# First chunk of a gated recurrent block: where normalized token blocks lie, and when the first weights are issued

**Profile.** How to read it: one execution, slowest core, us unless ns; L and a number is a source line. 1 busy time by engine, 2 the same in 40 slices (tenths; PEclk the granted TensorE clock), 3 DMA queues, 4 the chain that set the end, 5 groups by cost and what they waited for, 6 DMA issues and landing times.

```text
span 1371.4 us, 18533 instructions; the slowest of 8 cores (1369.3 to 1371.4 us)
## 1 busy us (share of the span) xinstructions
PE 1345.8 (98%) x6400; PEld 617.7 (45%) x6400; DVE 726.8 (53%) x695; ACT 756.8 (55%) x811; POOL 181.0 (13%) x334
## 2 busy tenths in 40 slices
PE   3999999999999999999999999999999999999999
PEld 2444444444444444444444444444444444444444
DVE  4664177754286227774437614767444740576633
ACT  2756578744175567683436557876434655778300
POOL 4111110111011110111111111101111111101110
PEclk9999999999999999999999999999999999999999
DMA  9788977679662322248874232235876223223574
GB/s 222 141 190 173 181 151 153 144 133 184 176 176 78 102 71 81 63 62 157 189 187 136 78 100 81 70 66 82 155 184 187 77 81 103 71 81 51 84 134 128
DMA packets 57594, 170.08 MB, mean 124 GB/s; under 512 B 7712, under 2 KB 7712, under 8 KB 57504
## 3 DMA queue, kind: packets, MB, share of 16 engines
q0 software_dynamic: 35328, 100.68, 38.2%
q1 hardware_dynamic: 22176, 68.22, 15.6%
HBM read 181.46 MB, written 34.60 MB: 158 GB/s over the span
## 4 chain that ended last, share of the span: by engine, by line
PE 98%; DMA 1%; SPq 0%; issue 0%; ACT 0%; POOL 0%; DVE 0%; ACTq 0%; POOLq 0%; DVEq 0%
PE pb L324 97%; DMA xa<-xt 1%; PE pb L347 1%; PE pb L337 0%; SPq L850 0%; POOL xtn L777 0%; ACT xn L574 0%; ACT xn L571 0%; DVE xa L504 0%; SPq L848 0%; POOL ring L801 0%; ACTq L567 0%; DVEq L503 0%; POOLq L774 0%; POOLq L786 0%
## 5 line engine op out<-in xcount | busy, mean ns | idle before, releaser
L324 PE MATMUL pb<-y,ring 128*128 128x512 bf16 x2304 | 497.9, 379 | 0.0
L324 PEld LDWEIGHTS pb<-y,ring 128*128 128x128 bf16 x2304 | 225.4, 98 | 271.8
L324 PE MATMUL pb<-xn,ring 128*128 128x512 bf16 x1536 | 335.2, 381 | 1.4 <-ACT xn L571 1.4
L324 PEld LDWEIGHTS pb<-xn,ring 128*128 128x128 bf16 x1536 | 150.6, 98 | 183.5 <-issue 4.4
L324 PE MATMUL pb<-xs,ring 128*128 128x512 bf16 x1024 | 226.2, 379 | 0.0
L449 DVE SCALAR_TENSOR_TENSOR tmp<-u,cv,tmp 128x1024 f32<-128x1024 bf16 x96 | 123.3, 1284 | 118.0 <-ACT tmp L630 112.9
L324 PE MATMUL pb<-gg,ring 128*128 128x512 bf16 x768 | 170.0, 379 | 0.0
L324 PEld LDWEIGHTS pb<-xs,ring 128*128 128x128 bf16 x1024 | 100.2, 98 | 120.8
L439 DVE SCALAR_TENSOR_TENSOR xs<-xn,cv,sh 128x1024 bf16<-128x1024 bf16 x32 | 41.1, 1284 | 207.1 <-ACT sh L609 207.1
L625 ACT ACTIVATE u<-pb 128x1024 bf16<-128x1024 f32 x48 | 49.2, 1025 | 165.9 <-PE pb L324 165.9
L467 DVE TENSOR_TENSOR_SCAN tmp<-al,sc,tmp 128x1024 f32<-128x1024 f32 x48 | 112.8, 2351 | 7.5 <-DVE tmp L463 6.2
(11 more groups left out here) (73 smaller groups left out, 1029.9 us busy)
## 6 DMA issues: line engine op xcount, KB each, us to landing
xa<-x SPq DMA_DIRECT2D x32, 512.0 KB, 10.4
out<-xa SPq DMA_DIRECT2D x31, 512.0 KB, 6.1
xt_sb<-xt SPq DMA_DIRECT2D x27, 512.0 KB, 7.1
ring<-lwi_s POOLq DMA_DIRECT2D x36, 384.0 KB, 3.4
ring<-lwg_s POOLq DMA_DIRECT2D x36, 384.0 KB, 3.4
ring<-wo POOLq DMA_DIRECT2D x32, 384.0 KB, 7.4
ring<-wi_s POOLq DMA_DIRECT2D x36, 256.0 KB, 3.3
ring<-wg_s POOLq DMA_DIRECT2D x36, 256.0 KB, 3.0
```

What stands on the lines that cost most here:

```text
L324: mm = e.matmul(psum[n % 4][:, h * HT:(h + 1) * HT], w[:, k * 128:(k + 1) * 128], moving(k, h), start=(k == 0), stop=(k == nk - 1))
```

**Timings so far.**

| what | measured |
|---|---|
| median time; the profiled execution's own time, its span | 1373.59; 1372.92, 1371.4 us |
| TensorE busy, whole span; share of the chain that ended last | 1345.8 us (98%); 98% |
| TensorE busy in 0 to 12.6, 12.6 to 25, 25 to 37, 37 to 60 us | 0.00, 4.10, 10.67, 23.00 us |
| statistics of one block on VectorE: two halves together, then merging | 1.29, 0.21 us |
| statistics begin, blocks 0, 1, 4, 5, 6, 7 (each behind its load) | 6.85, 9.18, 15.45, 17.28, 20.12, 22.74 us |
| reciprocal on VectorE; normalization of one block on GpSimd | 0.16; 1.19 us |
| weight blocks 0 to 3 issued | 7.37, 12.52, 16.06, 20.49 us |
| weight blocks 0 to 3 stored again (the store waits for the landing) | 16.92, 21.53, 24.49, 26.42 us |
| ScalarE eviction of one block of tokens | 1.02 us |

**Task.**

```python
xn = layernorm(x)                                   # over the 1024 channels
u, gate = xn @ Wi.T, xn @ Wg.T                      # 1536 channels
v = causal_conv4(u) + conv_b
ig, rg = sigmoid(v @ lru_Wi.T + bi), sigmoid(v @ lru_Wg.T + bg)
alpha = exp(-8 * softplus(lam) * rg)
h = scan(h_t = alpha * h_{t-1} + sqrt(1 - alpha**2 + 1e-6) * ig * v)
k = square(relu(shift_mix(xn, mu_k) @ W_k.T))
r = sigmoid(shift_mix(xn, mu_r) @ W_r.T)
out = x + (gelu(gate) * h) @ Wo.T + r * (k @ W_v.T)
```

**Patch.** In the first chunk the normalized block b goes into columns of `y` (free until the convolution writes it), so that eight blocks have a place each. VectorE takes each block's reciprocal alone, behind the next block's statistics, and GpSimd computes the bias itself. ScalarE takes three deviations ahead of each eviction. TensorE transposes five blocks ahead of the first group and the rest one group earlier; blocks 4 to 7 use two pairs of banks in turn instead of one. GpSimd issues weight blocks 0, 1 and 2 ahead of normalizations 5, 6 and 7 (behind the landing of token blocks 6 and 7), and blocks 3 to 6 behind all eight.

```diff
-LN_FIRST = ((0, 1), (1, 3), (3, 5), (5, 7), (7, 8))
...
-    def normal(b):
+    def normal(c, b):
+        if c == 0:
+            return y[:, b * D:(b + 1) * D]
...
-        return banks[:, 1:4:2]
+        lo = 1 + 4 * (b % 2)
+        return banks[:, lo:lo + 3:2]
...
         def transpose_first(b):
             normalized(e, 0, b)
-            if b >= 5:
-                e.wait_ge(a_ev, b)
-            elif b >= 2:
+            if b >= 2:
                 e.wait_ge(a_ev, b - 1)
...
-        for b in range(4):
+        for b in range(5):
             transpose_first(b)
...
                     if first == 1:
-                        transpose_first(4)
+                        transpose_first(5)
                     elif first == 2:
-                        transpose_first(5)
                         transpose_first(6)
-                    elif first == 3:
                         transpose_first(7)
...
     def vector_program(e):
+        def reciprocal_first(b):
+            e.wait_ge(a_sd, b + 1)
+            e.reciprocal(rstd[:, b:b + 1], sd[:, b:b + 1]).then_inc(v_rs, 1)
...
-            if c > 0:
+            if c == 0 and b > 0:
+                reciprocal_first(b - 1)
...
-        for lo, hi in LN_FIRST:
-            deviation(0, lo, hi)
-            for b in range(lo - 2, hi - 2):
-                if b >= 0:
-                    evict_first(b)
-        evict_first(NB - 2)
-        evict_first(NB - 1)
+        for b in range(NB):
+            deviation(0, b, b + 1)
+            if b >= 3:
+                evict_first(b - 3)
+        for b in range(NB - 3, NB):
+            evict_first(b)
...
         def normalize_first(b):
-            e.wait_ge(v_ln, ln_set(0, b))
-            if b >= N_XTN:
-                e.wait_ge(p_t, b - N_XTN + 1)
-            e.tensor_scalar(normal(b), tokens(0, b), rstd[:, b:b + 1], nmr[:, b:b + 1],
+            e.wait_ge(v_rs, b + 1)
+            e.tensor_scalar(nmr[:, b:b + 1], mv[:, 2 * b:2 * b + 1], rstd[:, b:b + 1], -1.0,
+                            ALU.mult, ALU.mult).then_inc(g_nm, 1)
+            e.wait_ge(g_nm, b + 1)
+            e.tensor_scalar(normal(0, b), tokens(0, b), rstd[:, b:b + 1], nmr[:, b:b + 1],
                             ALU.mult, ALU.add).then_inc(g_xtn, 1)
+        for b in range(NB):
+            if b == 5:
+                e.wait_ge(d_f[6], 16)
+                first_weights(0)
+            elif b > 5:
+                e.wait_ge(d_f[7], 16)
+                first_weights(b - 5)
+            normalize_first(b)
+        for m in range(3, RING):
+            first_weights(m)
```

More of the change, by code:

```diff
@@ L174, in build_program @@
     g_id = sem("g_id")
+    g_nm = sem("g_nm")
     g_xtn = sem("g_xtn")
@@ L278, in first_banks @@
             return banks[:, lo:lo + 2]
-        return banks[:, 1:4:2]
+        lo = 1 + 4 * (b % 2)
+        return banks[:, lo:lo + 3:2]
     def ln_set(c, b):
-        sets = LN_SETS if c else LN_FIRST
-        n = [lo <= b < hi for lo, hi in sets].index(True) + 1
-        return n if c == 0 else len(LN_FIRST) + len(LN_SETS) * (c - 1) + n
+        if c == 0:
+            return b + 1
+        n = [lo <= b < hi for lo, hi in LN_SETS].index(True) + 1
+        return NB + len(LN_SETS) * (c - 1) + n
     def xn_landed(e, c, h):
@@ L337, in transpose_first @@
                 mm = e.matmul(first_banks(b)[:, j // 4, j % 4, :],
-                              normal(b)[:, j * 128:(j + 1) * 128], ident[:, :],
+                              normal(0, b)[:, j * 128:(j + 1) * 128], ident[:, :],
                               start=True, stop=True)
@@ L347, in transpose @@
                 mm = e.matmul(psum[n % 4][:, j * 128:(j + 1) * 128],
-                              normal(b)[:, j * 128:(j + 1) * 128], ident[:, :],
+                              normal(c + 1, b)[:, j * 128:(j + 1) * 128], ident[:, :],
                               start=True, stop=True)
@@ L411, in stats @@
                            ).then_inc(v_bs, 1)
-            if c > 0:
+            if c == 0 and b > 0:
+                reciprocal_first(b - 1)
+            elif c > 0:
                 e.wait_ge(a_sd, ln_set(c - 1, b))
-                e.wait_ge(v_ln, ln_set(c - 1, b))
+                if c == 1:
+                    e.wait_ge(g_nm, b + 1)
+                else:
+                    e.wait_ge(v_ln, ln_set(c - 1, b) - NB)
             e.wait_ge(v_bs, 2 * i + 2)
@@ L422, in scales @@
             e.wait_ge(a_sd, ln_set(c, lo))
-            if c > 0:
-                for b in range(lo, hi):
-                    normalized(e, c - 1, b)
+            for b in range(lo, hi):
+                normalized(e, c - 1, b)
             e.reciprocal(rstd[:, lo:hi], sd[:, lo:hi]).then_inc(v_rs, 1)
@@ L511, in vector_program @@
         e.wait_ge(v_ms, 5)
-        due = []
         for b in range(NB):
             stats(0, b)
[L516 to L519, removed]
+        reciprocal_first(NB - 1)
         for c in range(NCH):
@@ L555, in normalize @@
         def normalize(c, b):
-            e.wait_ge(v_ln, ln_set(c, b))
+            e.wait_ge(v_ln, ln_set(c, b) - NB)
             if b >= N_XTN:
                 e.wait_ge(p, NG * (c - 1) + pair_done(p_t_of(c - 1, "t", b - N_XTN)))
-            else:
-                e.wait_ge(p_t, NB)
-            e.activation(normal(b), tokens(c, b), AF.Identity,
+            e.activation(normal(c, b), tokens(c, b), AF.Identity,
                          bias=nmr[:, b:b + 1], scale=rstd[:, b:b + 1]
@@ L773, in normalize_first, with first_weights @@
         def normalize_first(b):
-            e.wait_ge(v_ln, ln_set(0, b))
-            if b >= N_XTN:
-                e.wait_ge(p_t, b - N_XTN + 1)
-            e.tensor_scalar(normal(b), tokens(0, b), rstd[:, b:b + 1], nmr[:, b:b + 1],
-                            ALU.mult, ALU.add).then_inc(g_xtn, 1)
+            e.wait_ge(v_rs, b + 1)
+            e.tensor_scalar(nmr[:, b:b + 1], mv[:, 2 * b:2 * b + 1], rstd[:, b:b + 1], -1.0,
+                            ALU.mult, ALU.mult).then_inc(g_nm, 1)
+            e.wait_ge(g_nm, b + 1)
+            e.tensor_scalar(normal(0, b), tokens(0, b), rstd[:, b:b + 1], nmr[:, b:b + 1],
+                            ALU.mult, ALU.add).then_inc(g_xtn, 1)
+        def first_weights(m):
+            nm, j, _ = WORDER[m]
+            e.dma_start(wview(0, nm, j), w_in[nm].ap()[j * 128:(j + 1) * 128, :]
+                        ).then_inc(d_w[m], 16)
+        for b in range(NB):
[8 more added lines that the diff above has]
+            first_weights(m)
         for c in range(NCH):
@@ L783, in gpsimd_program @@
                 s = wslot(c, m)
[L784 to L794, removed]
+                if i < RING:
+                    continue
+                cb_, mb = divmod(i - RING, NW)
+                n = WORDER[mb][2]
+                if mb >= NKEPT:
+                    n = p_t_of(cb_, *n)
+                e.wait_ge(p, NG * cb_ + pair_done(n))
+                if cb_ == 0 and mb < NKEPT:
+                    e.wait_ge(d_s[s], landed(mb, RING))
                 if c == 0 or m >= NKEPT:
@@ L802, in gpsimd_program @@
                             ).then_inc(d_w[s], 16)
[L803 to L806, removed]
     def sync_program(e):
```

**Effect.** Change in run time: -0.19%.

The changed kernel took 1371.28 us (median of 13 runs) against 1373.59 for the kernel before, run beside it: the ratio is 0.9981, 95% interval [0.9973, 0.9989], so it is faster by about 2.3 to 2.6 us. Ratios, and means over runs further down, leave out the runs in which a die (four of the eight cores) was slowed.

What follows compares the result with a forecast made beforehand. TensorE was taken to set the end, so the gain was its earlier start plus waits removed behind it: 1.6 + 0.85 + 1.33 = 3.8 us, from 1373.6 to 1369.8 us, range 1367.2 to 1371.9.

Steps and rivals of the forecast that it cites:

- an earlier start of TensorE's matmuls: Start-up, first group of matmuls: from 24.95 to about 23.3 us, set by the first weight, a gain of 1.6 us.
- two stretches taken out behind it: TensorE: block 4's transpose (0.85 us) moves ahead of the start; the 1.33 us wait between two transposes goes.
- A gain of over 0.2%: Whole kernel: faster by over 0.2% was given 0.70, within 0.2% 0.27, slower 0.03.
- TensorE's start sets the end: Whole kernel: TensorE's matmuls hardly pause once running, so the change is worth their earlier start plus waits removed behind it.
- Tokens alone land by 18 us, VectorE then paces blocks at 1.7 us, GpSimd at 1.6: Start-up: 4.2 MB of tokens at 320 GB/s land by about 18 us instead of 22.7; VectorE then paces the blocks.
- The first group waits for weight 0, issued at about 18.6 and 4.6 us on its way; gain 1.6: First matmul group: weight 0, issued behind normalization 4, sets its start at about 23.3 us.
- The transpose of block 4 leaves the path, 0.85: TensorE: block 4's transpose, 0.85 us, moves ahead of the first group into idle time.
- The bank wait goes, 1.33: TensorE, behind the start: the 1.33 us wait between two transposes on one pair of banks goes away.
- Weights 1 to 3 arrive at about 26, 28.5 and 31, just ahead of their use: Weight loads behind the first group: expected just ahead of use at about 27.8, 31 and 33 us.
- the sum: Total forecast gain: 1.6 + 0.85 + 1.33 = 3.8 us, from 1373.6 to 1369.8.

**Why the prediction was right, and which term was off.**

The forecast was 1369.8 us, 3.8 us faster, from an earlier start of TensorE's matmuls and two stretches taken out behind it. Measured were 1371.28 us and 2.3 us: the direction and the places were right, the size was not. The time lies near the upper end of the forecast range (1371.9). A gain of over 0.2% had been given a chance of 0.70; it came out at 0.19%, interval 0.11 to 0.27%, so whether it passed that line is open.

**Main cause.** The gain comes from the stretch up to the fourth group of matmuls, the last that weight blocks 0 to 3 do for the first half of the first chunk (512 tokens); from there on every core needs the same 1335.0 to 1335.4 us. Over half of it comes with the second pair of PSUM banks for blocks 4 to 7: with that edit alone the kernel before took 1372.05 us against 1373.79 (ratio 0.9989, interval [0.9979, 0.9999]), since the transpose of block 6, right behind that of block 5, no longer waits 1.33 us for the eviction of block 5. In the changed kernel, where late weights would take part of that time anyway, it is worth less, about 0.6 us. An earlier first group (24.87 to 23.83 us, mean of the cores of one execution each; 25.1 to 23.6 over two and three traces with the same instructions up to there) and the transpose of block 4 moved ahead of it add to that, and weights that arrive late take 0.88 us back. These further parts are read from the traces; neither was run alone.

Point by point:

- *TensorE's start sets the end.* Right: the gains of the first 36 us, 2.05 us by the mean of the cores, are the 2.0 us by which the mean span of the same two executions fell.
- *Tokens alone land by 18 us, VectorE then paces blocks at 1.7 us, GpSimd at 1.6.* Right in the main: on six cores the DMA engines moved at most 12 GB/s between 18 and 19 us, and these cores took the last block's statistics from 19 to 20 us instead of 22 to 24. Where the loads kept up, VectorE went from block to block in 1.52 to 1.56 us and GpSimd in 1.61 (18.59 to 20.20 on the slowest core), so GpSimd set the pace, by a little. On that core the first block had landed only at 9.15, and everything lay 2 us later.
- *The first group waits for weight 0, issued at about 18.6 and 4.6 us on its way; gain 1.6.* Right in kind: all eight cores wait 2.6 to 3.3 us for it. It was issued at 18.7 to 21.3 and took 3.9 to 4.6 us; the gain was 1.04 in the profiled executions and 1.5 by all traces that have these instructions, so this size is not clearly off.
- *The transpose of block 4 leaves the path, 0.85.* The stretch became 0.56 us shorter. The 0.85 us was the price of the place right behind the first group, and the transpose of block 5 now stands there (0.45 to 0.86 us to the next group); what is saved is a transpose further back, about 0.45 us, and where the last 0.1 us comes from was not traced. The transposes of blocks 5 and 7 moved up by a group, that of block 6 stayed behind the second.
- *The bank wait goes, 1.33.* Exactly so on all cores.
- *Weights 1 to 3 arrive at about 26, 28.5 and 31, just ahead of their use.* This step failed. Weight 3 was stored again at 31.2 to 35.2, and six of eight cores waited 0.6 to 1.35 us for it, two of those also for weight 2; in the mean 0.88 us went there, which the sum had at nothing.

Why they were late was tested. GpSimd issues weights 0 to 2 between the normalizations of blocks 4 to 7, about 2.2 us for each pair (on the slowest core at 21.34, 23.68, 25.89 and, for weight 3, 28.10), while TensorE does not yet need those blocks. Ahead of the first issue the DMA engines stand nearly idle, on the slowest core for about 4 us. With the four weights issued ahead of normalizations 0 to 3 instead, no group waited for a weight and the time was 1370.35 us (0.9977 [0.9968, 0.9986]; mean of the runs 1370.3 against the changed kernel's 1371.2); with them in a row behind block 4 those waits went as well, but weight 0 took up to 6.1 us, and the time did not fall (1372.00). With the loads of weights 4 to 6 held back, weight 3 landed about 1 us sooner and two cores still waited.

GpSimd's issue cannot simply be handed to another queue: by the Trainium skill, "DMA: Bandwidth & Descriptors", section "SWDGE vs HWDGE vs iDMA", a transfer that changes the data type has to be issued from GpSimd. In every trace here the f32 to bf16 loads are on GpSimd's queue, and no run tried another. The same page of the Trainium skill, section "Anatomy of one DMA — SWDGE (gpsimd) path", gives about 2.0 us plus bytes over 436 GB/s for a load, an estimate of 3.2 us for the 0.52 MB read here; the trace has 3.9 to 4.6 us with the issue instruction of 0.7 us in it for weight 0, and 5.8 to 7.6 for weight 3 with others in flight, so the Trainium skill's figure holds roughly for the load that has the engines nearly to itself.

The wait for banks and the waits for weights also overlap, which the sum did not allow for. With one pair of banks put back into the changed kernel, the 1.33 us wait returned on all cores but waits for weights shrank from 0.88 to 0.16 us, and the time was 1371.84 us: the banks are worth 1.33 us where nothing else waits, and about 0.6 (1.33 - 0.72) here, where 0.72 us (0.88 - 0.16) of the wait would have gone to the weights. Over the runs the mean of the cores ended 0.6 us later (1368.7 against 1368.0).

Nor was the order on ScalarE, three deviations ahead of each eviction, free. In the changed kernel it is hidden behind the wait for weight 0. With the weights early it set the start, since the eviction of block 3 then stands behind the statistics of block 6; with two deviations ahead the first group started at 22.77 instead of 24.13 and the time was 1369.12 us (0.9964 [0.9952, 0.9977]). That normalized blocks lie in `y`, and that GpSimd computes the bias, was not tried apart from the rest.

**What to carry to other kernels.**

Where a start-up has several gates that come due within a microsecond or two of each other (tokens, weights, buffers, the order on an engine), the gain of removing one ends at the next: work out when each of them is due on every core, not only the one that ends last. Loads that are moved behind others should not stand behind compute that nobody needs yet in the program order of the engine that issues them: here that alternation made the last of four late. But loads issued in a row slow down the first of them, so taking out the alternation alone did not lower the time; starting the loads earlier did. The time of eight cores is that of the slowest one, so an order that is as good in the mean but spreads the cores loses. For the same reason one profiled execution is a sample: here the start of the matmuls moved by 0.4 to 0.5 us between executions of the same instructions.

**What the runs showed of the hardware that was not expected.**

- With the same instructions up to that point, the first token block reached VectorE between 5.80 and 10.16 us on the eight cores of one execution. The two cores on which it came last (9.15 and 10.16) are those with the longest spans (1370.5 and 1369.9, the others 1366.4 to 1368.5).
- Over the runs the slowest core ended 1.2 us behind the mean of the eight before (24 runs), 1.6 in the changed kernel, and 2.6 with weights 0 to 3 in a row.
- The first eight matmuls of 512 columns took 3.57 us, eight later ones 1.89. The ratio, 1.9, is close to that of the two clock levels, 1.2 and 2.4 GHz, yet the granted clock reads 1.00 in both stretches, so that the first ran at the lower level is not shown. TensorE had run only transposes, with pauses, before it. On the changed kernel's slowest core the last columns of the rows below are granted clock, DMA share and GB/s; the first holds eight matmul records, the second eighteen.

```profile
25.30:28.50 3.20, 3.20 (x8) 1.17 (x9) 0.00 (x0) 0.00 (x0) 2.98 (x5) 1.00 0.85 162
35.30:39.00 3.70, 3.70 (x18) 1.69 (x18) 0.00 (x0) 0.06 (x1) 0.00 (x0) 1.00 1.03 188
```
